# Five of the sixteen output blocks stored in 8 groups of rows

## The diff under test

For blocks 4, 6, 8, 10 and 12 the rows of a block are laid on the partitions in another order: with g = p // 16 and q = p % 16, partition p holds the four rows from 4 (8q + g) on. The store then has the outer dimension g of 8 in memory, 16 runs of 1 KB in each group, 32 rows apart. ScalarE's copy to `half_sum` picks the columns of `sum_t` in the same order. The other blocks stay as they were.

```diff
+    GROUPED = (4, 6, 8, 10, 12)
...
         out_v = out.rearrange("(b p t) k -> b p t k", b=BLOCKS, t=TPB)
+
+        out_g = out.rearrange("(b q g t) k -> b g q t k", b=BLOCKS, g=8, t=TPB)
...
                 sp.wait_ge(normed_ready, b + 1)
-                sp.dma_start(out_v[b], normed[:, b % 2, :, :]).then_inc(stored[b % 2], 16)
+                to = out_g[b] if b in GROUPED else out_v[b]
+                sp.dma_start(to, normed[:, b % 2, :, :]).then_inc(stored[b % 2], 16)
...
-                nc.scalar.copy(half_sum[:, :, :],
-                               sum_t[:, b % 2, :].rearrange("m (p t) -> m t p", t=TPB)[:, t:t + HALF, :]
-                               ).then_inc(half_ready, 1)
+                if b in GROUPED:
+                    nc.scalar.copy(half_sum[:, :, :].rearrange("m t (g q) -> m t g q", g=8),
+                                   sum_t[:, b % 2, :].rearrange("m (q g t) -> m t g q", g=8, t=TPB)[:, t:t + HALF]
+                                   ).then_inc(half_ready, 1)
+                else:
+                    nc.scalar.copy(half_sum[:, :, :],
+                                   sum_t[:, b % 2, :].rearrange("m (p t) -> m t p", t=TPB)[:, t:t + HALF, :]
+                                   ).then_inc(half_ready, 1)
```

## The program it belongs to

```python
h = x @ W                      # x: 8192 x 64, W: 64 x 64
y = x + (adj @ h + b)          # adj: 8192 x 8192, float32
m, v = mean(y, -1), var(y, -1)
out = (y - m) / sqrt(v + 1e-5) # 8192 x 64
```

## The kernel as it stood

| what | value |
|---|---|
| median of three runs (lowest to highest) | 666.84 us (666.67 to 667.54) |
| the profiled execution's own time, and its span | 666.95 us, 665.2 us |
| TensorE matmuls busy | 556.1 us (84%) |
| VectorE busy | 606.2 us (91%) |
| ScalarE busy | 75.9 us (11%) |
| GpSimd busy | 275.3 us (41%) |
| DMA, mean over the span | 411 GB/s |
| a block's store, from issue to landing (median) | 7.0 us |

### One profiled run, no edit

How to read it: one execution, slowest core, us unless ns; L and a number is a source line. 1 busy time by engine, 2 the same in 40 slices (tenths; PEclk the granted TensorE clock), 3 DMA queues, 4 the chain that set the end, 5 groups by cost and what they waited for, 6 DMA issues and landing times.

```text
span 665.2 us, 11691 instructions
## 1 busy us (share of the span) xinstructions
PE 556.1 (84%) x5184; PEld 421.3 (63%) x5184; DVE 606.2 (91%) x429; ACT 75.9 (11%) x205; POOL 275.3 (41%) x336
## 2 busy tenths in 40 slices
PE   4698688898788798788898878898888899799896
PEld 4587566566555476555575556565655566589896
DVE  2899999998999999999999999999999999999997
ACT  3400000001010100101001010100101001011120
POOL 7604443325443334542335442434533435437610
PEclk9989888998889989889988979988889979899898
DMA  8999999999999999999999999999999999999991
GB/s 350 424 422 420 420 421 420 421 420 422 422 420 423 422 423 421 424 422 422 421 422 423 421 423 423 423 421 423 422 422 422 421 424 422 423 419 420 418 407 67
DMA packets 41164, 273.07 MB, mean 411 GB/s; under 512 B 5296, under 2 KB 7216, under 8 KB 9264
## 3 DMA queue, kind: packets, MB, share of 16 engines
q0 software_dynamic: 38016, 268.45, 97.0%
q1 hardware_dynamic: 2880, 4.20, 1.8%
q10 hardware_dynamic: 240, 0.03, 0.0%
HBM read 270.57 MB, written 2.10 MB: 410 GB/s over the span
## 4 chain that ended last, share of the span: by engine, by line
DMA 41%; PE 38%; POOL 9%; DVE 8%; issue 4%; ACT 0%; POOLq 0%; DVEq 0%; ACTq 0%
DMA ring<-in_adj_dram,quarter 41%; PE acc L326 33%; POOL ring L509 9%; DVE ring L467 7%; PE acc L331 3%; PE rows_ps L346 1%; PE acc L339 1%; POOL quarter L503 0%; DVE slope L454 0%; ACT sum_t L279 0%; DVE stats L416 0%; DVE late_moments L436 0%; DVE late_stats L434 0%; DVE root L458 0%; PE late_ps L352 0%
## 5 line engine op out<-in xcount | busy, mean ns | idle before, releaser
L467 DVE STREAM_TRANSPOSE ring<-ring 128x2048 f32<-128x2048 f32 (+1 forms) x264 | 587.9, 2238 | 52.7 <-DMA ring<-in_adj_dram,quarter 49.9
L326 PE MATMUL acc<-ring,h 128*64 128x256 f32 x3584 | 451.6, 403 | 89.6 <-DVE ring L467 89.6
L326 PEld LDWEIGHTS acc<-ring,h 128*64 128x64 f32 x3584 | 310.4, 145 | 203.6 <-DVE ring L467 96.9
L509 POOL DMA_INDIRECT ring<-in_adj_dram,quarter x248 | 234.5, 945 | 347.8 <-PE acc L326 280.6
L331 PE MATMUL acc<-ring,h 128*64 128x128 f32 x1024 | 62.4, 278 | 3.8 <-DVE ring L467 2.7
L331 PEld LDWEIGHTS acc<-ring,h 128*64 128x64 f32 x1024 | 59.1, 140 | 5.1 <-issue 2.9
L263 ACT ACTIVATE sum_t<-acc,bias_col 128x256 f32<-128x256 f32 x22 | 10.4, 474 | 243.6 <-PE acc L326 243.6
L233 ACT COPY rows_sb<-rows_ps 128x128 f32<-128x128 f32 x30 | 8.0, 266 | 215.9 <-PE rows_ps L346 215.9
L339 PEld LDWEIGHTS acc<-x_t,ident 128*64 128x64 f32 x256 | 26.7, 178 | 7.1 <-issue 6.9
L339 PE MATMUL acc<-x_t,ident 128*64 (+1 forms) x256 | 27.3, 265 | 0.0
L346 PEld LDWEIGHTS rows_ps<-fold,half_sum 128*128 128x128 f32 x120 | 15.6, 190 | 10.7 <-issue 10.7
(11 more groups left out here) (43 smaller groups left out, 47.7 us busy)
## 6 DMA issues: line engine op xcount, KB each, us to landing
ring<-in_adj_dram,quarter POOLq DMA_INDIRECT x248, 17.6
ring<-in_x_dram SPq DMA_DIRECT2D x1, 2048.0 KB, 8.3
out_dram<-normed SPq DMA_DIRECT2D x15, 128.0 KB, 7.0
ring<-in_adj_dram,piece POOLq DMA_INDIRECT x16, 26.2
out_dram<-late_normed SPq DMA_DIRECT2D x4, 32.0 KB, 2.0
w<-in_L_gnn_W_dram ACTq DMA_DIRECT2D x2, 16.0 KB, 6.4
bias_col<-in_L_gnn_b_dram ACTq DMA_DIRECT2D x1, 0.2 KB
```

The lines of the kernel that those rows point to most:

```text
L326: return nc.tensor.matmul(bank(2 * i)[e * F:(e + 1) * F, 0:2 * P], h[:, chunk, :], rows, start=(chunk < 2), stop=(chunk >= CHUNKS - 2))
L467: return nc.vector.transpose(at, at)
L509: pool.indirect_dma_start(ring[:, s, n % RING, :], None, adj_quarters, bass.IndirectOffsetOnAxis(ap=quarter[:, j:j + 1], axis=0),).then_in ...
```

## A guess before measuring

The prediction took the kernel to be bound by DMA transfers where the change acts; five stores putting 1.6 to 2.2 us more work on eight engines, with little slack, gave about 1.5 us more, 668.3 us, range 664.8 to 669.4 us.

## On the chip

New time over old: 1.0019, so close to no change.

The changed kernel takes 668.14 us (median of 22 runs, 667.52 to 669.41) against 666.88 us (22 runs, 666.67 to 667.83): 1.26 us more, a ratio of 1.0019 with a 95% interval of 1.0013 to 1.0025. The profiled execution took 668.18 us, its span is 666.4 us.

A forecast was written before the change was run, and what follows sets the result against it.

The forecast's parts named there:

- VectorE follows the landings in the loop: Main loop: VectorE turns each part in 2.31 us, then waits; transfer time before 632 us reaches the end almost whole.
- eight engines would get 1.6 to 2.2 us more work: Five changed stores: twice their share on eight DMA engines, 1.6 to 2.2 us more there, as much less on the others.
- slower: Whole kernel: the outcome class of a longer time, chance 0.40; about 1.5 us more was expected, at most 669.4 us.
- within 0.2%: Whole kernel: the outcome class of a time changed by no more than 0.2%, chance 0.28.
- faster case: Whole kernel: if the eight relieved engines lag now, up to 2.2 us fall away, 664.8 us; faster had chance 0.32.
- the tail run on computing engines from 632 us on: Tail: the landing at 631.9 us still holds VectorE up by 0.60 us; from there computing engines set the pace.
- 8 outer groups would be dealt to 8 engines: Changed stores: 8 outer groups can go to 8 DMA engines only, where 128 runs went to all 16.
- The price of a store: Store queue q1: a block of 128 KB costs each engine 0.31 us by bytes alone, or 0.44 us by queue time.
- 0.44 us by the queue's share of the span: Queue q1: 12.0 us per engine, less 5.0 us for reading x, leaves 7.0 us; a block is a sixteenth.
- The engines end nearly together: Last full slice: at 407 GB/s still, no DMA engine seems to have 2 us to spare.
- The way to a faster kernel: DMA engines: the eight relieved may be those lagging now, for instance through instruction fetches, 2.7 us on each of eight.
- head start of 0.4 us: Forecasts for thirteen blocks and for 4 groups: loaded engines were about 0.4 us ahead of the slowest, subtracted from the loss.

## Looking back

### Why the prediction was right

**The cause.** Shared among 8 DMA engines instead of 16, the five stores make the slowest engine of each load later, and a load counts only when that engine is done. At a load near 584 us the mean of the 16 engines' end times is 584.28 us before and 584.26 us after, but the slowest lies 1.83 us behind the mean before and 2.79 us after. With the same five blocks in 16 groups, so that all 16 engines share the store while rows and copy are still rearranged, the kernel took 666.95 us and the lag was 1.90 us. The change as made took 668.14 us, against 666.88 us before.

**Slower, and by how much.** The forecast was 668.3 us, from the argument that VectorE follows the landings in the loop and that eight engines would get 1.6 to 2.2 us more work. The first holds, and the second with its lower end. The forecast gave slower a chance of 0.40 only, and 1.26 us is 0.19% and so by a hair inside its class "within 0.2%", which had 0.28. Its faster case is also off by a little: 2.2 us less than the median of 666.84 us is 664.6 us, not 664.8 us.

**Where the loss shows.** VectorE's turn at the last landing before the tail starts at 632.50 us instead of 631.94 us, and the last turn of the kernel waits 0.56 us for its landing, which it did not before; 0.56 and 0.56 are 1.12 of the 1.2 us in the span. The forecast had the tail run on computing engines from 632 us on, and for the second half that failed. On the last load but one the slowest engine ends at 652.54 us before and at 652.08 us after, so no later; on the last load it ends at 653.98 and at 655.33 us, because one engine alone takes 3.25 us or more for it; the next slowest is done at 653.31 us. That the stores caused this hold-up is not shown; a packet of instructions runs at that time, from 653.15 us on. How the two halves share the loss can differ from run to run, as the runs after spread over 1.9 us; only one of them was traced, and the trace with 16 groups has that turn 0.31 us earlier than the kernel before at the same time in all. With thirteen stores in 8 groups, or the five in 4 groups, the whole loss stands in the first place: the turn starts at 635.36 and 634.91 us, 3.42 and 2.97 us late, and the last turn does not wait.

**Eight engines.** That 8 outer groups would be dealt to 8 engines stood on no row of the profile. The packet counts show it: 2880 on the store queue before, 2840 with five stores in 8 groups, 2820 with them in 4 groups, 2776 with thirteen in 8 groups, which is one report of an end for each engine used. The Trainium skill, "DMA: Bandwidth & Descriptors", section "Why a DMA increments its semaphore by 16 and not by 1", states that the number of engines is the largest up to 16 that divides the slowest dimension of both sides; the counts here agree for 16, 8 and 4. Its further statement that these are the lowest-numbered engines is shown by no run here, as the trace has no engine numbers.

**The price of a store was set too high at its upper end.** The forecast allowed 0.31 us a block by bytes and 0.44 us by the queue's share of the span. The slowest engine's lag rose from 2.03 to 2.31 us with the second changed store, from 2.22 to 2.54 us with the third and from 2.46 to 2.79 us with the fourth: about 0.3 us each, so the bytes had it right. The 0.44 us came from counting the first read of x at the full rate and the last block, which goes out in small packets, like the others. The 128 packets of x took 91.1 us of engine time, 5.7 us on each engine and not 5.0; the 1,920 store packets of 1 KB took 88.6 us, which is 0.37 us on each engine for a block.

**"The engines end nearly together" was wrong.** The forecast read that from a rate of 407 GB/s in the last full slice. In the kernel before, the first and the last engine of a load are already 3.4 us apart in the loop and 5.6 us apart on the last load. A mean rate hid this: a load is issued a median of 17.6 us before it lands, so engines in front had others to go on with. The sum came out all the same, since an engine that took the extra work was not far in front of the slowest: the first changed store moved the lag by nothing that shows (2.04 us before it, 2.03 us after), and the next three moved it by about their full price. Four stores of 0.31 us are 1.24 us, and 1.26 us were measured. That the two agree so closely is in part luck, since only 0.56 us of it stands at the landing that starts the tail.

**The way to a faster kernel** that the forecast named, that the relieved engines might be the ones that lag, held at most for one of the two engines that lag most. Before the first changed store these two are 2.04 and 1.84 us behind the mean, after it 2.03 and 1.61 us, after the second 2.31 and 1.29 us: the plain reading is that the slowest was relieved and the next one loaded, so that they changed places. With the stores on 4 engines both were relieved, from 2.13 and 1.76 to 1.68 and 1.36 us with the first store; with the second the loaded ones passed them. This is read from the sorted lags alone, and no run put the load on the other eight. Whether instruction fetches made the old spread was not tested, but the traces point there. Their 19 packets of 16 KB take 1.07 us each; in the kernel before, the slowest lag rises from 1.14 to 2.07 us between two neighbouring loads, 161.1 and 163.6 us, and one such packet starts at 163.1 us. With the five blocks in 16 groups that packet starts at 161.1 us, and the lag jumps one load earlier.

**The loss adds up.** With blocks 0 to 12 in 8 groups the kernel took 670.37 us, 3.48 us over the kernel before; 13 times 0.31 us, less a head start of 0.4 us, is 3.6 us. With the five blocks in 4 groups it took 670.14 us, 3.25 us more; 5 times three extra shares of 0.31 us is 4.65 us, 1.4 us more. A head start larger than the 0.4 us expected is the main term: after two stores, 1.86 us of extra work, the lag stood only 0.38 us above that of the kernel before. Two smaller terms go in opposite directions: of the fifth store only 0.28 us shows in the lag at the landing that starts the tail, and near 504 us the lag rose by 0.91 us with no store there.

### What to carry to other kernels

When every DMA engine is busy all the time, what counts is the load of the slowest engine, and a small store that goes to half of them puts twice its share there even though the mean rate is unchanged; it is free only as far as the loaded engines are ahead of the slowest. Give the outer dimension of a store a size that 16 divides, so that all 16 engines share it; the order of rows behind it cost nothing here. Packet counts of the store's queue tell how many engines took part, and the times of a load's 16 increments tell how far the engines are apart, which no mean share does.

### What the runs showed of the hardware

- Sixteen DMA engines under an even stream are not level. In the kernel before, the spread among the increments of a load is 1.8 us at 40 us, 2.3 us at 130 us and 3.3 us at 164 us, mostly in two jumps, and stays between 3.3 and 3.8 us up to 627 us. The slowest engine's lag behind the mean falls from 2.1 to 1.7 us over these 186 loads, so a lag once made is made good slowly or not at all.
- The engines' mean stays put while a few of them fall behind: 584.24 to 584.36 us at the same load in four of the kernels, though the spread goes from 3.4 us before to 7.8 us with the stores on 4 engines. With thirteen stores on 8 engines and a spread of 6.6 us at that load the mean slips too, to 585.23 us, and the rate falls to 411 GB/s in two slices. The slip falls on two loads that were issued late, 4.2 us before their first increment, which fits engines that ran out of work; no run tested it.
- The semaphore that counts the stores of even blocks was updated 128 times before (8 stores by 16 engines) and 93 times after: three stores by 16, five by 8, and 5 more, which is one single update for each store on 8 engines. It comes some 8 us before the other eight (315.32 us and 323.72 to 324.23 us for the first changed store, issued at 314.19 us). The section of the Trainium skill named above says that the issuing sequencer writes the remainder at once; the count agrees.
